# A graph kernel on one core: the source product moves from the node loop to the edge stage, and ranks are counted in two streams

## The chip, the cores and the metric

The kernel runs on one core of one Trainium2 chip. The metric is the device time of one execution in microseconds. Before the change three timed runs gave 3591.85, 3592.36 and 3597.19 us, median 3592.36 us.

## The reference

One graph layer over 50000 nodes of 256 fp32 features and 75000 edges: 12500 random pairs in both directions and one loop per node, sorted by the second index. Cut to what matters:

```python
h    = concat(x[row], x[col])                 # row = src, col = dst
msgs = silu(h @ W1.T + b1) @ W2.T + b2
agg  = segment_sum(msgs, row) / (count(row) + 1e-8)
gi, gh = agg @ w_ih.T + b_ih, x @ w_hh.T + b_hh
r = sigmoid(i_r + h_r); z = sigmoid(i_z + h_z); n = tanh(i_n + r * h_n)
x_new = (1 - z) * n + z * x
out  = layernorm(x + gamma * layernorm(x_new) + beta)
```

`W1` has a half for the source node and one for the destination node. So `x[row] @ W1a.T + x[col] @ W1b.T + b1` can be made from two products per node, the source product and the destination product, which the edges then pick up.

## The kernel before

Products in fp32 are split: a matrix is a high part in float32r (ACT copies it, rounded) and a low part, the rest (DVE subtracts). A split product is three products, high x high, high x low and low x high, of two matmuls each, as 256 features are two chunks of 128 (`KC`): six matmuls. Nodes go in 391 tiles of 128 rows (`NT`).

**Setup** (to 38 us): weights are loaded, transposed and split; the edges are loaded as 128 x 586, and a column of 128 edges is the unit. `tile_i` is the node tile of each edge's source. Two columns are a pair (293 pairs).

**Edge stage** (38 to 813 us). `macro_steps` walks over 98 macro steps, each of four node tiles and three pairs (the last of three tiles and two pairs). Per node tile: PE transposes x (L381), ACT makes its high part (`high`, L457) and DVE the low part (`low`, L524), PE makes the destination product onto a bank that already holds b1 (`product`, L391), ACT evacuates it (`evacuate`, L473), and SP stores four tiles at once to `xb_rows` in HBM (`store`, L354). Per pair, PE counts for each edge how many earlier edges have the same node tile: DVE makes a one-hot of the tile for both columns (`onehots`, L509), PE multiplies it with `tri` (edges before it in its own column), `rest` (what the last column still lacks) and `ones16` (the other column) into two rank banks, six matmuls of 392 columns per pair (`ranks`, L397), and DVE reads each edge's rank out of the banks (`read_ranks`, L517). From rank and tile DVE makes an index into a table (`indices`, L539: `rank << 9 | tile`), and POOL scatters the edges' payload (lane and destination) into this table in HBM, one indirect DMA per column, six per macro step (L583). ACT copies the payload for it (`payload`, L480), and before that waits until the scatters of two macro steps earlier have landed. Every engine runs its list of these stages in a fixed order, which is written out in its `step`.

At the end of the stage PE makes `wc`, the product of W2 and w_ih, and DVE takes the largest count per tile; if no tile has more than 256 edges (`FAST` = 2 rounds of 128), the fast path of the node loop is taken. It is taken here.

**Node loop** (from about 829 us). `run` gives each engine a list of (offset, stage) pairs; in iteration c an engine does its stages in the order of the list, each for tile c + offset. The loop is unrolled six times (`XS`). Per tile:

- PE, in this order: `spread_sources(c)`, four matmuls that give each edge its source's product (L906, L907); `transpose_mean(c-1)` (L926); `hidden_gates(c)` and `input_gates(c-1)`; `source_product(c+1)`, six matmuls of 256 columns (L872) into the bank `b_a`; `sum_messages(c)` (L917, L918); `transposes(c+2)`; `hidden_candidate(c)` (L896 and L872). The last waits for `cand_in_done` of tile c-1.
- DVE: 21 stages, among them, in order, `add_destinations(c)` (L1055), `mean_low(c-1)` (L1041), then shift, statistics, gates, select, new state, x low part, `norm_gamma`, `reset_gate(c-1)` (L1071), `candidate_input(c-1)` (L1078), `number(c)` (L1113), `source_low(c+1)` (L1083), `inverse`, `add_beta` (L1136), `residual`.
- ACT: `mean_high(c-1)` (L961), x high part, copy of the selection, two SiLU for the messages, second norm, gates, `source_high(c+1)` (L1008), candidate, `scale_sum(c)`.
- POOL: two gathers of destination rows (L1220), the messages' low part (L1233), small norm arithmetic, a difference.
- SP: the load of x four tiles ahead (L832) and the store of the output five tiles behind (L836).

## Time and profile before

| | before |
|---|---|
| median of the timed runs | 3592.36 us |
| profiled execution, its own time | 3598.29 us |
| its span | 3596.6 us |
| PE busy | 3464.2 us (96%) |
| DVE busy | 3199.6 us (89%) |
| POOL busy | 2647.2 us (74%) |
| ACT busy | 2216.7 us (62%) |
| PE's share of the chain that ended last | 76% |
| HBM traffic | 208.78 MB read, 103.22 MB written |

PE is TensorE, DVE VectorE, ACT ScalarE, POOL GpSimd, SP SyncE; PEld is TensorE's weight load, which overlaps its matmuls. An operation's duration includes the time in which the next one is already started, so the cadence, from start to start, is shorter than the duration. Idle time "<-" names what ended it.

### The profile page before, as it was taken

What the parts mean: (1) busy time and instruction counts of PE and PEld (TensorE: products, weight loads), DVE (VectorE), ACT (ScalarE), POOL (GpSimd) and SP (SyncE); (2) the same over time, 40 slices, a digit from 0 to 9 for tenths busy, and PEclk for the clock granted to TensorE, in tenths of its full rate; (3) what the DMA queues carried; (4) which work ended last, traced back from release to release, by engine and by line L of the source; (5) the groups of instructions that cost most, each with busy time, mean ns of one, the idle gap of its engine ahead of it and who ended that gap; (6) DMA issues with size and microseconds to landing.
All of it is one profiled execution on the core that took longest, in us unless ns stands there. A gap on an engine that the chain in (4) does not pass through costs nothing.

```text
span 3596.6 us, 90585 instructions
## 1 busy us (share of the span) xinstructions
PE 3464.2 (96%) x23720; PEld 3071.5 (85%) x23721; DVE 3199.6 (89%) x10586; ACT 2216.7 (62%) x5589; POOL 2647.2 (74%) x3189
## 2 busy tenths in 40 slices
PE   6999999988999999999999999999999999999998
PEld 5777777767999999999999999999999999999997
DVE  6888888776999999999999999999999999999998
ACT  3555555545666666666666666666666666666665
POOL 4777777775777777777777777777777777777775
PEclk9999999998999999999999999999999999999999
DMA  4333333332222222222222222222222222222221
GB/s 130 136 135 135 135 135 135 134 112 70 76 76 73 73 76 76 74 75 73 76 76 74 72 76 76 74 73 74 76 75 74 73 75 76 74 74 73 76 76 55
DMA packets 200734, 312.60 MB, mean 87 GB/s; under 512 B 47542, under 2 KB 149718, under 8 KB 200696
## 3 DMA queue, kind: packets, MB, share of 16 engines
q1 hardware_dynamic: 144408, 209.29, 17.3%
q0 software_dynamic: 56288, 102.89, 10.2%
q8 instruction: 14, 0.23, 0.0%
q14 instruction: 24, 0.20, 0.0%
HBM read 208.78 MB, written 103.22 MB: 87 GB/s over the span
## 4 chain that ended last, share of the span: by engine, by line
PE 76%; DVE 1%; issue 0%; POOL 0%; ACT 0%; DMA 0%; SPq 0%; DVEq 0%; POOLq 0%; ACTq 0%
PE bank L872 53%; PE bank L926 4%; PE bank L918 3%; PE bank L917 3%; PE bank L906 3%; PE bank L932 2%; PE bank L907 2%; PE bank L861 2%; PE bank L896 2%; PE bank L934 1%; PE bank L863 1%; DVE sb_pre L1055 0%; DVE sb_xn L1094 0%; DVE sb_stats L1099 0%; DVE sb_cand_in L1078 0%
## 5 line engine op out<-in xcount | busy, mean ns | idle before, releaser
L1220 POOL DMA_INDIRECT sb_got<-xb_rows,sb_slot x782 | 777.3, 994 | 196.2 <-issue 193.1
L1233 POOL TENSOR_TENSOR sb_msg_l<-sb_msg,sb_msg_h 128x512 fp32r<-128x512 f32 x391 | 572.5, 1464 | 217.5 <-ACT sb_msg L977 209.4
L872 PE MATMUL bank<-sb_whh,sb_xh 128*128 128x512 f32 (+1 forms) x3128 | 706.2, 348 | 0.0
L583 POOL DMA_INDIRECT edge_table<-sb_pay,sb_index x586 | 577.2, 985 | 165.3 <-issue 116.9
L872 PE MATMUL bank<-sb_wc,sb_mh 128*128 128x512 f32 (+1 forms) x3128 | 679.4, 340 | 0.0
L872 PEld LDWEIGHTS bank<-sb_wc,sb_mh 128*128 128x128 f32 x3128 | 509.2, 189 | 72.7
L872 PEld LDWEIGHTS bank<-sb_whh,sb_xh 128*128 128x128 f32 x3128 | 477.6, 190 | 35.4
L872 PE MATMUL bank<-sb_wc,sb_ml 128*128 128x512 f32 (+1 forms) x1564 | 399.6, 336 | 0.0
L961 ACT ACTIVATE sb_mh<-bank 128x384 fp32r<-128x384 f32 x391 | 192.4, 492 | 334.9 <-PE bank L926 334.9
L872 PE MATMUL bank<-sb_whh,sb_xl 128*128 128x512 f32 (+1 forms) x1564 | 396.7, 335 | 0.0
L1008 ACT ACTIVATE sb_ah<-bank 128x256 fp32r<-128x256 f32 x391 | 150.2, 384 | 366.8 <-PE bank L872 366.8
L391 PE MATMUL bank<-sb_w1b,sb_xt_high 128*128 128x256 f32 x1564 | 298.4, 312 | 57.0 <-DVE sb_xt_low L524 56.9
L1227 POOL TENSOR_TENSOR sb_diff<-sb_xs,sb_cand 128x256 f32<-128x256 f32 x391 | 290.0, 742 | 70.8 <-ACT sb_cand L1002 70.2
L391 PEld LDWEIGHTS bank<-sb_w1b,sb_xt_high 128*128 128x128 f32 x1564 | 225.8, 189 | 98.8 <-DVE sb_xt_low L524 78.9
L1253 POOL TENSOR_TENSOR sb_rstd<-sb_arg,sb_columns 128x2 f32<-128x2 f32 (+1 forms) x393 | 284.6, 724 | 30.7
L473 ACT ACTIVATE sb_rows<-bank 128x256 f32<-128x256 f32 x391 | 149.2, 382 | 255.8 <-PE bank L391 254.6
L517 DVE CUSTOM_DVE_ANT_0 sb_scratch<-bank,sb_onehot 128x392 f16<-128x392 f32 x586 | 305.0, 557 | 0.3 <-PE bank L397 0.3
L1136 DVE TENSOR_TENSOR sb_xbeta<-sb_xs,sb_beta_b 128x256 f32<-128x256 f32 x391 | 304.1, 778 | 0.1
L872 PEld LDWEIGHTS bank<-sb_wc,sb_ml 128*128 128x128 f32 x1564 | 266.7, 188 | 33.9
L872 PEld LDWEIGHTS bank<-sb_whh,sb_xl 128*128 128x128 f32 x1564 | 265.3, 188 | 35.2
L1013 ACT ACTIVATE sb_mean<-bank,sb_inv 128x256 f32<-128x256 f32 x391 | 186.1, 476 | 173.4 <-DVE sb_inv L1118 172.9
L1055 DVE TENSOR_TENSOR sb_pre<-bank,sb_got 128x512 f32<-128x512 f32 x391 | 270.5, 692 | 19.2 <-PE bank L907 3.0
(145 smaller groups left out, 9817.8 us busy)
## 6 DMA issues: line engine op xcount, KB each, us to landing
sb_xs<-in_x_dram SPq DMA_DIRECT2D x390, 128.0 KB, 2.0
out_dram<-sb_out_sb SPq DMA_DIRECT2D x390, 128.0 KB, 1.7
sb_x<-in_x_dram SPq DMA_DIRECT2D x97, 512.0 KB
xb_rows<-sb_rows SPq DMA_DIRECT2D x97, 512.0 KB
sb_got<-xb_rows,sb_slot POOLq DMA_INDIRECT x782, 2.9
edge_table<-sb_pay,sb_index POOLq DMA_INDIRECT x586
sb_whh_raw<-in_L_gnn_w_hh_dram SPq DMA_DIRECT2D x1, 768.0 KB, 12.5
sb_wih_raw<-in_L_gnn_w_ih_dram SPq DMA_DIRECT2D x1, 768.0 KB, 14.1
```

Source lines behind the costliest of these rows:

```text
L391: last = nc.tensor.matmul(row_bank[q % 2][:, 0:D], xt[:, q % 2, d, :], w[:, d, :], start=False, stop=(n == 5), skip_group_check=True)
L517: nc.vector.tensor_tensor_reduce(out=scratch[:, half, :], in0=rank_bank[half][:, 0:NW], in1=onehot[:, q, half, :], scale=1.0, scalar=0.0, ...
L583: pool.indirect_dma_start(table, bass.IndirectOffsetOnAxis(ap=index[:, c % 2, n:n + 1], axis=0), pay[:, c % 2, n:n + 1], None, bounds_chec ...
L872: mm = nc.tensor.matmul(bank, left(k), right[:, k, a:z], start=first and n == 0, stop=last and n == 5)
L961: nc.scalar.activation(mh[:, c % 2, :], b_mean[:, 0:3 * P], ACT.Copy).then_inc(S["mh_done"], 1)
L1013: nc.scalar.activation(mean[:, c % 2, 0:D], b_sum[:, 0:D], ACT.Copy, scale=inv[:, 1, c % 2:c % 2 + 1]).then_inc(S["mean_ready"], 1)
L1055: nc.vector.tensor_tensor(pre[:, c % 2, :], b_pre[:, :], got[:, c % 3, :], ALU.add).then_inc(S["pre_ready"], 1)
L1136: nc.vector.tensor_tensor(xbeta[:, c % 3, :], xs[:, c % XS, :], beta_b[:, :], ALU.add).then_inc(S["xbeta_done"], 1)
L1220: pool.indirect_dma_start(got[:, c % 3, r * D:(r + 1) * D], None, xb_rows, bass.IndirectOffsetOnAxis(ap=slot[:, (c // GROUP) % 2, r, c % G ...
L1227: nc.gpsimd.tensor_tensor(diff[:, c % 2, :], xs[:, c % XS, :], cand[:, c % 2, :], ALU.subtract).then_inc(S["diff_done"], 1)
L1233: nc.gpsimd.tensor_tensor(msg_l[:, c % 2, :, :], msg[:, :, :], msg_h[:, c % 2, :, 0:D].bitcast(F32), ALU.subtract).then_inc(S["msg_l_done" ...
L1253: nc.gpsimd.tensor_tensor(rstd[:, c % 3, k], arg[:, c % 3, k], columns[:, 0:2][:, k], ALU.pow).then_inc(S["rstd_done"], 1)
```

## The change

- The source product of every node tile is made in the edge stage, in `product`, right behind the destination product and from the same split x: six more matmuls per tile into `a_bank` (banks 6 and 7). ACT makes its high part (`source_high`), DVE its low part (`source_low`), both into `parts`, and SP stores them to a new tensor `xa_rows` in HBM, 1 MB per macro step. `high` now waits for the source product of two tiles back (`amm_done`).
- In the node loop `source_product`, `source_high`, `source_low` and the bank `b_a` go. SP loads the two parts of tile c+2 (`load_parts`, 256 KB, three buffers), and `spread_sources` waits for that load.
- Ranks are counted in two streams, one for the first columns of the pairs and one for the second. Each rank bank belongs to one stream and needs only `rest` and `tri`: four matmuls per pair. The table index is `rank << 10 | odd << 9 | tile`, so the streams take alternate rows of the table. The number of rounds is made from twice the larger count of the two streams, with two more operations on 392 elements on DVE at the end of the stage.

```diff
+RS = ES + 1
...
+AS = 3
...
+        xa_rows = nc.dram_tensor("xa_rows", [N, 2, D], F32, kind="Internal").ap()
...
-                    nc.vector.tensor_copy(tile_f[:, :], tile_i[:, :])
-                    dve.wait_ge(prep, 2)
+                    nc.vector.tensor_copy(tile_f[:, :], tile_i[:, :]).then_inc(prep, 1)
+                    dve.wait_ge(prep, 3)
+                    odd = tile_i[:, 0:EC].rearrange("p (c h) -> p c h", h=2)[:, :, 1]
+                    nc.vector.tensor_scalar(odd, odd, TW, None, ALU.bitwise_or)
...
+                        parts_out, np_, nq = node_rows(xa_rows.rearrange("n h d -> n (h d)"), u, c)
+                        sp.wait_ge(al2_done, 2 * MT * u + (MT * c + tiles_of(c)))
+                        sp.dma_start(parts_out, parts[0:np_, c % 2, 0:nq, :, :].rearrange("p q h d -> p q (h d)").bitcast(F32)).then_inc(a_stored[c % 2], 16)
...
+                        if k >= 2:
+                            pe.wait_ge(al2_done, 2 * MT * u + (k - 1))
+                        n = 0
+                        for xt, w in ((xt_high, w1a[0]), (xt_high, w1a[1]), (xt_low, w1a[0])):
+                            for d in range(KC):
+                                last = nc.tensor.matmul(a_bank[q % 2][:, 0:D], xt[:, q % 2, d, :], w[:, d, :], start=(n == 0), stop=(n == 5))
+                                n += 1
+                        last.then_inc(amm_done, 1)
...
                     def ranks(u, c, q):
 
-
                         g = MP * c + q
                         first = g == 0
-                        if not first:
-                            pe.wait_ge(rank_read[0], 2 * MP * u + g)
-                            count(0, rest, q - 1, 0)
-                            count(0, ones16, q - 1, 1)
-                        pe.wait_ge(onehot_ready, 2 * MP * u + (g + 1))
-                        count(0, tri, q, 0, first, True).then_inc(rank_mm[0], 1)
-                        if not first:
-                            pe.wait_ge(rank_read[1], 2 * MP * u + g)
-                            count(1, rest, q - 1, 1)
-                        count(1, ones16, q, 0, first)
-                        count(1, tri, q, 1, False, True).then_inc(rank_mm[1], 1)
+                        for half in range(2):
+                            if first:
+                                pe.wait_ge(onehot_ready, 1)
+                            else:
+                                pe.wait_ge(rank_read[half], 2 * MP * u + g)
+                                count(half, rest, q - 1, half)
+                                pe.wait_ge(onehot_ready, 2 * MP * u + (g + 1))
+                            count(half, tri, q, half, first, True).then_inc(rank_mm[half], 1)
 
                     def step(u, c):
                         for q in range(tiles_of(c)):
...
-                            act.wait_ge(rowmm_done, 2 * MT * u + (k - 1))
+                            act.wait_ge(amm_done, 2 * MT * u + (k - 1))
...
+                    def source_high(u, c, q):
+                        k = MT * c + q
+                        act.wait_ge(amm_done, 2 * MT * u + (k + 1))
+                        if q == 0 and c >= 2:
+                            act.wait_ge(a_stored[c % 2], 16 * u + 16 * (c // 2))
+                        nc.scalar.activation(parts[:, c % 2, q, 0, :], a_bank[q % 2][:, 0:D], ACT.Copy).then_inc(ah2_done, 1)
...
+                    def source_low(u, c, q):
+                        k = MT * c + q
+                        dve.wait_ge(ah2_done, 2 * MT * u + (k + 1))
+                        nc.vector.tensor_tensor(parts[:, c % 2, q, 1, :], a_bank[q % 2][:, 0:D], parts[:, c % 2, q, 0, :].bitcast(F32),
+                                                ALU.subtract).then_inc(al2_done, 1)
...
-                        nc.vector.scalar_tensor_tensor(out=index[:, c % 2, 0:b], in0=rank_i[:, c % 2, 0:b], scalar=ES,
+                        nc.vector.scalar_tensor_tensor(out=index[:, c % 2, 0:b], in0=rank_i[:, c % 2, 0:b], scalar=RS,
...
+                            if q >= 1:
+                                source_low(u, c, q - 1)
+                            elif c >= 1:
+                                source_low(u, c - 1, MT - 1)
...
+                    def load_parts(u, c):
+                        if c >= AS:
+                            sp.wait_ge(S["pre_done"], XS * u + (c - AS + 1))
+                        sp.dma_start(part[0:rows_of(c), c % AS, :, :].rearrange("p h d -> p (h d)").bitcast(F32),
+                                     tile_rows(xa_rows.rearrange("n h d -> n (h d)"), u, c)).then_inc(a_loaded[c % AS], 16)
...
-                        run(sp, ((LOAD, load), (STORE, store)), -LOAD, NT - STORE)
+                        run(sp, ((LOAD, load), (LOAD_PARTS, load_parts), (STORE, store)), -LOAD, NT - STORE)
...
-                    def source_product(u, c):
+                    def hidden_gates(u, c):
                         pe.wait_ge(S["xl_done"], XS * u + (c + 1))
-                        if c >= 1:
-                            pe.wait_ge(S["a_ready"], XS * u + c)
-                        split_product(b_a[:, 0:D], *x_parts(c), w1a, 0, D, True, True).then_inc(S["a_done"], 1)
-
-                    def hidden_gates(u, c):
                         if c >= 2:
                             pe.wait_ge(S["trz_done"], XS * u + (c - 1))
                         split_product(b_rz[c % 2][:, :], *x_parts(c), whh, 0, 2 * D, True, False)
 
                     def hidden_candidate(u, c):
+                        pe.wait_ge(S["xl_done"], XS * u + (c + 1))
                         if c >= 1:
                             pe.wait_ge(S["cand_in_done"], XS * u + c)
...
                     def spread_sources(u, c):
 
-                        pe.wait_ge(S["a_ready"], XS * u + (c + 1))
+                        pe.wait_ge(a_loaded[c % AS], 16 * (XS // AS) * u + 16 * (c // AS + 1))
                         pe.wait_ge(S["selt_copied"], XS * u + (c + 1))
                         if c >= 1:
                             pe.wait_ge(S["pre_ready"], XS * u + c)
                         for r in range(FAST):
-                            nc.tensor.matmul(b_pre[:, r * D:(r + 1) * D], sel_t[:, c % 3, r * P:(r + 1) * P], ah[:, c % 2, :], start=True, stop=False)
-                            last = nc.tensor.matmul(b_pre[:, r * D:(r + 1) * D], sel_t[:, c % 3, r * P:(r + 1) * P], al[:, c % 2, :], start=False, stop=True)
+                            nc.tensor.matmul(b_pre[:, r * D:(r + 1) * D], sel_t[:, c % 3, r * P:(r + 1) * P], part[:, c % AS, 0, :], start=True, stop=False)
+                            last = nc.tensor.matmul(b_pre[:, r * D:(r + 1) * D], sel_t[:, c % 3, r * P:(r + 1) * P], part[:, c % AS, 1, :], start=False, stop=True)
                         last.then_inc(S["pre_done"], 1)
...
-                        run(pe, ((0, spread_sources), (-1, transpose_mean), (0, hidden_gates), (-1, input_gates), (1, source_product), (0, sum_messages),
+                        run(pe, ((0, spread_sources), (-1, transpose_mean), (0, hidden_gates), (-1, input_gates), (0, sum_messages),
...
-                    def source_high(u, c):
-                        act.wait_ge(S["a_done"], XS * u + (c + 1))
-                        if c >= 2:
-                            act.wait_ge(S["pre_done"], XS * u + (c - 1))
-                        nc.scalar.activation(ah[:, c % 2, :], b_a[:, 0:D], ACT.Copy).then_inc(S["ah_done"], 1)
...
-                    def source_low(u, c):
-                        dve.wait_ge(S["ah_done"], XS * u + (c + 1))
-                        nc.vector.tensor_tensor(al[:, c % 2, :], b_a[:, 0:D], ah[:, c % 2, :].bitcast(F32), ALU.subtract).then_inc(S["a_ready"], 1)
...
-                                  (-1, reset_gate), (-1, candidate_input), (0, number), (1, source_low), (0, inverse),
+                                  (-1, reset_gate), (-1, candidate_input), (0, number), (0, inverse),
```

## Rows read from the trace of the kernel before

**Rows 1.** Busy time by stage: stretch, its length, busy us and count per engine, granted clock, DMA share.

```profile
37.78:795.00 757.22, 690.62 (x4879) 540.53 (x4879) 614.05 (x2343) 384.90 (x1266) 587.25 (x674) 1.00 0.39 134
...
850.00:3570.00 2720.00, 2718.80 (x18555) 2486.78 (x18554) 2538.20 (x8114) 1797.18 (x4251) 2020.19 (x2447) 1.00 0.25 74
```

**Rows 2.** Timeline of PE in the node loop: start us, duration us, instruction, count.

```profile
2000.78 0.64 PE L872 MATMUL bank<-sb_w1a,sb_xh 128*128 128x256 f32 x4
...
2001.48 0.28 PE L917 MATMUL bank<-sb_msg_h,sb_sel 128*128 128x258 f32 x1
```

**Rows 3.** Timeline of all engines in the node loop, the ring's instructions.

```profile
2002.24 0.19 PEld L896 LDWEIGHTS bank<-sb_hn_bias,sb_ones 128*128 128x128 f32 x1
...
2004.15 0.49 ACT L961 ACTIVATE sb_mh<-bank 128x384 fp32r<-128x384 f32 x1 [0.85 <-PE bank L926]
...
2004.68 0.42 DVE L1041 TENSOR_TENSOR sb_ml<-bank,sb_mh 128x256 fp32r<-128x256 f32 x1 [0.16 <-ACT sb_mh L961]
...
2006.32 1.48 POOL L1233 TENSOR_TENSOR sb_msg_l<-sb_msg,sb_msg_h 128x512 fp32r<-128x512 f32 x1 [0.69 <-ACT sb_msg L977]
...
2008.53 0.42 DVE L1078 SCALAR_TENSOR_TENSOR sb_cand_in<-sb_u_sb,bank 128x256 f32<-128x256 f32 x1
...
2009.28 0.19 PEld L896 LDWEIGHTS bank<-sb_hn_bias,sb_ones 128*128 128x128 f32 x1
```

**Rows 4.** Waits, 1000 to 3400 us: total us, times, longest; last row a group.

```profile
DVE sb_mean L1113 <- PE bank L918: 79.4, 338, 0.2
...
DVE sb_ml L1041 <- ACT sb_mh L961: 27.1, 169, 0.2
...
L1083 DVE TENSOR_TENSOR sb_al<-bank,sb_ah 128x256 fp32r<-128x256 f32 x341 | 141.4, 415 | 0.0
```

**Rows 5.** Groups and waits, 100 to 780 us: count, busy us, mean ns, idle before.

```profile
L583 POOL DMA_INDIRECT edge_table<-sb_pay,sb_index x524 | 516.3, 985 | 147.3 <-issue 101.0 <-DVE sb_index L539 23.7 <-ACT sb_pay L480 22.6
...
ACT sb_pay L480 <- DMA edge_table<-sb_pay,sb_index: 105.8, 85, 3.6
...
PE bank L391 <- DVE sb_xt_low L524: 51.7, 82, 3.0
```

**Rows 6.** Timeline of PE in the edge stage, one pair step.

```profile
401.18 0.38 PE L381 MATMUL bank<-sb_ident,sb_x 128*128 128x128 f32 x2
401.45 0.34 PE L397 MATMUL bank<-sb_onehot,sb_rest 128*128 128x392 f16 x1
...
402.29 0.33 PE L397 MATMUL bank<-sb_onehot,sb_tri 128*128 128x392 f16 x1
...
403.16 0.38 PE L381 MATMUL bank<-sb_ident,sb_x 128*128 128x128 f32 x2
```

**Rows 7.** Timeline of DVE, ACT and POOL in the same stretch.

```profile
401.79 0.55 DVE L509 TENSOR_SCALAR sb_onehot<-sb_tiles,sb_tile_f 128x392 f16<-128x392 f16 x2
...
402.26 0.42 DVE L524 TENSOR_TENSOR sb_xt_low<-bank,sb_xt_high 128x256 fp32r<-128x256 f32 x1
...
402.59 0.56 DVE L517 CUSTOM_DVE_ANT_0 sb_scratch<-bank,sb_onehot 128x392 f16<-128x392 f32 x1
...
403.36 0.38 ACT L473 ACTIVATE sb_rows<-bank 128x256 f32<-128x256 f32 x1 [1.04 <-PE bank L391]
...
403.56 0.75 DVE L509 TENSOR_SCALAR sb_onehot<-sb_tiles,sb_tile_f 128x392 f16<-128x392 f16 x2
...
403.95 0.22 POOL L581 COPY sb_index_all<-sb_index 128x6 int32 x1
```

**Rows 8.** Timeline between the stages.

```profile
797.11 0.40 PE L391 MATMUL bank<-sb_w1b,sb_xt_low 128*128 128x256 f32 x2
...
806.26 0.97 POOL L583 DMA_INDIRECT edge_table<-sb_pay,sb_index  x1 [0.30 <-issue]
812.71 0.82 SPq L676 DMA_DIRECT2D sb_raw<-edge_table  x2
```

**Rows 9.** DMA queues, 100 to 780 us: packets, MB, share of 16 engines.

```profile
q1 hardware_dynamic: 25111, 91.40, 37.2%
```

More of the change, by code:

```diff
@@ L286, in build @@
         high2_done = sem("high2_done")
+        amm_done = sem("amm_done")
+        ah2_done = sem("ah2_done")
+        al2_done = sem("al2_done")
+        a_stored = [sem(f"a_stored{n}") for n in range(2)]
         low2_done = sem("low2_done")
@@ L433, in _ @@
                     product(0, MACROS - 1, LAST_MT - 1)
-                    pe.wait_ge(rank_read[0], PAIRS)
-                    count(0, rest, LAST_MP - 1, 0)
-                    count(0, ones16, LAST_MP - 1, 1, False, True).then_inc(counts_done, 1)
+                    for half in range(2):
+                        pe.wait_ge(rank_read[half], PAIRS)
+                        last = count(half, rest, LAST_MP - 1, half, False, True)
+                    last.then_inc(counts_done, 1)
                     pe.wait_ge(late_loaded, 64)
+                    pe.wait_ge(al2_done, NT)
                     for n, bank in enumerate(wc_bank):
-                        if n == 2:
-                            pe.wait_ge(low2_done, NT)
                         for half in range(2):
```

58 lines of the change are left out of this document (35 added, 23 removed).

## The prediction

> **What bounds the kernel now.** I read the busy time by stage first; it splits the run in two [rows 1]. In the node loop (850 to 3570 us) PE is busy 2718.8 of 2720 us, and one tile takes 2009.28 - 2002.24 = 7.04 us (two successive weight loads of one line [rows 3]); I use 7.03, which is the count of 341.5 such loads in 2400 us. DVE is busy 2538.2 / 2720 = 93% there. In the edge stage (38 to 795 us) PE is busy only 91%, and the bound is POOL: 524 scatters in 680 us, each (516.3 + 147.3) / 524 = 1.27 us with its gap [rows 5]. Six of them and a copy make 7.8 us, and a macro step (4 node tiles, 3 edge pairs) takes 680 / 87.3 = 7.79 us. The back-pressure is visible: ACT waits 105.8 us in `payload` for scatters to land, 85 times, and through ACT and DVE it reaches PE (51.7 us before the products) [rows 5]. So the node loop pays for every matmul, while the edge stage has PE time to spare.
>
> **Node loop, what goes.** `source_product` starts at 2000.78 and the next group at 2001.48 [rows 2]: 0.70 us of PE. PE alone would then need 7.03 - 0.70 = 6.33 us per tile. ACT loses `source_high`, DVE loses `source_low` (415 ns, of which some 0.33 us are its own, as its operations overlap by about 0.08) [rows 4]. I looked for what is late next. DVE waits 79.4 us for PE in `number` and 27.1 us for ACT in `mean_low` over 341 tiles [rows 4], 0.31 us per tile, and its busy time is 0.93 x 7.03 = 6.56. Without `source_low` it needs about 6.23 us: not a bound by itself, but nearly level with PE. What matters is therefore the ring through both. The rows follow it [rows 3]:
>
> - PE: weight load of `hidden_candidate` at 2002.24, then its seven matmuls, four of `spread_sources`, three of `transpose_mean`, until ACT starts `mean_high` at 2004.15: 1.91 us.
> - ACT to DVE: `mean_low` starts at 2004.68: 0.53 us.
> - DVE, in its fixed order through twelve more operations to the end of `candidate_input`: 2008.53 + 0.42 = 2008.95: 4.27 us.
> - `hidden_candidate` of the next tile waits for exactly that (`cand_in_done`), handover about 0.03 us (as from the end of `mean_high` to `mean_low`: 2004.64 to 2004.68).
>
> The ring is 1.91 + 0.53 + 4.27 + 0.03 = 6.74 us, and neither `source_product` nor `source_low` lies on it. Today it has 2009.28 - 2008.95 = 0.33 us of slack. It repeats: in 20 tiles from 1500 us on, the DVE stretch is 4.25 to 4.28 us and the slack 0.27 to 0.33. So PE will stand before `hidden_candidate`, and the tile falls to 6.75, not to 6.33. The message path just fits beside it: `message_low` ends at 2006.32 + 1.48 = 2007.80 [rows 3], and `sum_messages`, which started at 2001.48 [rows 2], would start at 2001.48 + 7.03 - 0.70 = 2007.81. A wait of 0.1 us there comes out of the 0.4 us that PE has over. Saving: 391 x (7.03 - 6.75) = 109.5 us. Bounds: 6.70 to 6.90 (129 to 51 us), the upper end if DVE operations that POOL lengthens fall worse than now.
>
> `load_parts` adds one SP issue of 256 KB per tile. It is issued two tiles (13 us) ahead behind an x load that lands in 2.0 us; it stands before the store of tile c-5 on SP, and its own wait (a spread three tiles back) is over by then. Nothing waits for it: 0, and up to 0.05 us per tile if gathers land later. PE will idle 0.4 us per tile; in the edge stage it idles 9% at a granted clock of 1.00 [rows 1], so I charge nothing for the clock.
>
> **Edge stage, what comes.** On PE a pair step runs from the transposes at 401.18 to those at 403.16: 0.27 us transposes, six counts at (402.29 - 401.45) / 5 = 0.167 us each, 0.70 us product [rows 6], 1.94 to 1.98 us. The macro step without waits is 3 x 1.94 + 0.92 = 6.74 us, and waits fill it to 7.79. The change adds 4 x 0.70 us and removes 3 x 2 x 0.167: 6.74 + 2.80 - 1.00 = 8.54 us. PE overtakes POOL (7.8) and becomes the bound.
>
> DVE gets a fourth kind of work per tile, and it waits in order: `source_low` of tile q-1 stands behind product q-1 and ACT's copy. From the start of the next transposes [rows 6, 7]: 0.20 us until a finished product releases ACT (403.16 to 403.36), 0.41 copy and handover, 0.34 `source_low`, 0.47 one-hots (401.79 to 402.26), 0.33 `low`, 0.97 both rank reads (402.59 to 403.56), 0.11 until the second is released: 2.83 us. A pair step of PE will be 0.24 + 4 x 0.167 + 2 x 0.70 = 2.30 us, so PE wants that rank for the second stream's `rest` at 2.30 + 0.24 + 0.33 = 2.87. In most steps it just fits. In the first step of a macro `indices` (0.11) comes in between: 0.1 us late. POOL's index copy falls on the one-hots of the same step, since it starts when the index is there; in the trace such a pair takes 0.75 instead of 0.55 us (copy at 403.95) [rows 7], another 0.2 where they meet. The GPSIMD Engine Reference of the Trainium skill (section Specifications) states that GpSimd shares its SBUF interfaces with VectorE and contends with VectorE instructions in a 2-port mode or with two SBUF inputs. Were that hit certain in every macro step, it would take 8.85 us and the run 15 us more than my sum; where it never meets, 8.64.
>
> I take 8.70 us per macro, between 8.54 (PE alone) and 9.1 (all pair steps late by 0.2). Then PE ends the stage at 37.8 + 97.75 x 8.70 = 888.2 instead of 797.5: +90.7 us.
>
> The DMA engines carry 91.4 / 87.3 = 1.05 MB per macro now at 37.2% of their time [rows 9], so 361 GB/s at full use; with 1.05 MB more in 8.7 us they are at two thirds. `parts` has two buffers and its store a whole macro step: hidden, and a wait before `source_high` if it were not. The scatters' landing is no longer urgent, since POOL has 0.9 us per macro over.
>
> **Between the stages.** POOL's last scatter starts 8.8 us after PE's last product (797.51 to 806.26) and the stage ends at 812.7 [rows 8]. With no backlog POOL will finish about 5 us after PE, so the stage ends some 5 us nearer to it: -5. The two added 392-wide operations for the counts, and the last parts store, lie beside the scatters. The first tile no longer makes its source product: -1. In the setup DVE gets one more operation on the odd edge columns and a wait, while PE still transposes weights there: 0 to +0.5, I take 0. The new table layout (two rows per rank) scatters and gathers as many entries as before: 0, as long as no tile has more than 128 edges in one stream; the mean is 75000 / 391 / 2 = 96, so I give the slow path no chance. Bounds together: -9 to +5.5.
>
> **Sum.** The profiled execution took 3598.3 us (span 3596.6): 3598.3 + 90.7 - 5 - 1 - 109.5 = 3573.5. The median of the timed runs is 5.9 us lower, so 3568.
>
> **Rivals.**
> 1. PE stays the bound in the node loop (6.33 us per tile). For: PE is 100% busy now and waits for no one. Against: the ring of 6.74. Time: 3568 - 391 x 0.42 = 3404. Chance 0.07.
> 2. Slower: the in-order wait of DVE for `source_low` binds all three pair steps of the edge stage. The loop spans two steps: 2.83 us, then 0.33 counts and 1.40 product, 4.57 for 2 x 2.30. There is almost no slack, so every long one-hot pair (+0.2), `indices` (+0.1) and a late first half (+0.33) is paid. At 5.2 per two steps the macro takes 3 x 2.6 + 1.64 = 9.44 and the run 3568 + 97.75 x 0.74 = 3640. It decides from where the edge stage costs what the node loop gives: 7.77 + (109.5 + 6) / 97.75 = 8.95 us per macro. Against: DVE is busy 81% now [rows 1] and the added 4 x 0.34 us bring it to 7.7 of 8.7. Chance of a clear loss 0.17.
> 3. Transfers bind the edge stage: below 230 GB/s sustained the macro takes 9.1 us, 3568 + 39 = 3607. Against: the two thirds above. Chance 0.05.
> 4. In between: macro 8.85 to 9.0, or the tile at 6.80, and gain and loss cancel within 0.2%: 0.11.
>
> My forecast, a gain of 8 to 50 us, has 0.60. "Faster by over 0.2%" (about 7 us, what a measurement of this kernel can tell) is 0.60 + 0.07 = 0.67; within 0.2% 0.13; slower 0.20. Range 3530 to 3625: below it is rival 1, above it the worse part of rival 2.
>
> **What would show it.** In the changed profile: the node loop at 6.75 us per tile, PE 94% busy there, its idle time before the weight load of `hidden_candidate`, released by DVE's `candidate_input`; DVE's wait in `number` gone. In the edge stage: 8.7 us per macro, ACT's wait in `payload` gone, POOL with gaps, PE waiting for rank reads. I am wrong if PE waits for the parts' loads, if a scatter or x load holds the edge stage, or if the node loop's ring opens somewhere that the present slack hides.

## The result and the profile after

The changed kernel takes 3646.76 us (median of three runs, 3645.96 to 3648.38), the kernel before 3592.36 beside it: a ratio of 1.0148, with a 95% interval of 1.0125 to 1.0171. It is slower by 1.5%. The forecast was 3568, range 3530 to 3625: wrong in its sign, and the time lies outside the range.

The profiled execution took 3645.96 us, its span is 3644.2, 47.6 longer than before. One row splits this. The load of the edge table by SP closes the edge stage; it stood at 812.71 before [rows 8] (operation, duration shortest/median/longest, first and last start):

```profile
L723 SPq DMA_DIRECT2D sb_raw<-edge_table x2: 372/398/425, 914.5 to 915.0; - x2
```

| | before | after | difference | predicted |
|---|---|---|---|---|
| to the end of the edge stage, us | 812.7 | 914.5 | +101.8 | +85.7 |
| from there to the end, us | 2783.9 | 2729.7 | -54.2 | -110.5 |
| macro step of the edge stage (mean), us | 7.77 | 8.84 | +1.07 | 8.70 |
| node tile (mean), us | 7.034 | 6.890 | -0.144 | 6.75 |

The macro step is, here and below, the time from 37.8 us to the end of the last destination product, over 97.75 steps, as in the forecast.

The edge stage cost 16 us more than forecast, and the node loop gave back half of what it should: 56 us less. The second is the larger error.

Busy time by stage of the kernel after (stretch, its length, busy us and count of PE, PEld, DVE, ACT and POOL, granted clock, DMA share, GB/s), which answers to [rows 1]:

```profile
37.78:900.00 862.22, 854.15 (x6626) 761.47 (x6627) 739.68 (x2730) 527.39 (x1657) 586.49 (x676) 1.00 0.66 235
950.00:3570.00 2620.00, 2550.18 (x15976) 2222.97 (x15975) 2446.38 (x7602) 1626.50 (x3800) 1987.97 (x2409) 1.00 0.37 114
```

In the edge stage PE is busy 99% (91% before): it is the bound, as forecast, and the DMA share is the two thirds of the working. In the node loop PE has dropped from 100 to 97% (the forecast had 94%), DVE has stayed at 93%, the granted clock is 1.00. No engine is full there, which fits a ring through several of them: a cycle of operations, each waiting for the one before it, that takes one tile to go round. The chain of work that ended last changed in the same way; PE had 76% of it before:

```profile
DVE 35%; PE 24%; issue 11%; ACT 3%; DVEq 1%; POOL 0%; DMA 0%; SPq 0%; ACTq 0%; POOLq 0%
```

The ring of the kernel after, from the timeline of all engines, which answers to [rows 3] (L944 is `hidden_candidate`, L1009 `mean_high`, L1082 `mean_low`, L1119 `candidate_input`):

```profile
2004.08 0.42 DVE L1119 SCALAR_TENSOR_TENSOR sb_cand_in<-sb_u_sb,bank 128x256 f32<-128x256 f32 x1
...
2004.62 0.19 PEld L944 LDWEIGHTS bank<-sb_hn_bias,sb_ones 128*128 128x128 f32 x1 [0.33 <-issue]
2004.65 0.35 PE L944 MATMUL bank<-sb_hn_bias,sb_ones 128*128 128x256 f32 x1 [0.18 <-DVE sb_cand_in L1119]
...
2006.55 0.49 ACT L1009 ACTIVATE sb_mh<-bank 128x384 fp32r<-128x384 f32 x1 [1.20 <-PE bank L974]
...
2007.07 0.43 DVE L1082 TENSOR_TENSOR sb_ml<-bank,sb_mh 128x256 fp32r<-128x256 f32 x1
...
2010.95 0.42 DVE L1119 SCALAR_TENSOR_TENSOR sb_cand_in<-sb_u_sb,bank 128x256 f32<-128x256 f32 x1
...
2011.48 0.19 PEld L944 LDWEIGHTS bank<-sb_hn_bias,sb_ones 128*128 128x128 f32 x1 [0.33 <-issue]
```

From weight load to weight load it is 6.86 us, in four pieces that close without slack: 1.93 to `mean_high`, 0.52 to `mean_low`, 4.30 to the end of `candidate_input` (2010.95 + 0.42 = 2011.37), and 0.11 until PE's weight load. Over 20 tiles the means are 1.945, 0.525, 4.28 and 0.118. The forecast had 1.91, 0.53, 4.27 and 0.03. The last piece is the one that is most off. The waits of 1300 to 3400 us (total, times, longest) show where PE stands:

```profile
PEld bank L944 <- issue: 96.7, 305, 1.4
DVE sb_pre L1096 <- PE bank L955: 67.9, 305, 0.3
...
PE bank L944 <- DVE sb_cand_in L1119: 45.4, 251, 1.2
```

All 305 weight loads of `hidden_candidate` have 0.32 us of idle time ahead of them. "issue" means that the view names no releaser, yet the matmul behind them names `candidate_input`. DVE's wait in `number` (79.4 us before [rows 4]) is gone; it waits in `add_destinations` (L1096) instead, once PE's `spread_sources` is late, which lies within the first piece of the ring.

The edge stage, 100 to 780 us, which answers to [rows 5]:

```profile
POOL sb_index_all L629 <- DVE sb_index L577: 57.0, 76, 1.2
PEld bank L423 <- DVE sb_rank L549: 37.3, 112, 0.6
DVE sb_onehot L541 <- issue: 8.7, 19, 0.5
```

POOL now waits for its indices, and ACT's wait in `payload` for landed scatters is gone. PE waits for rank reads. Besides, DVE stands 19 times before a one-hot with no releaser, once in four macro steps, which is where the unrolled loop jumps. The same wait stood in the trace of the kernel before, over the same stretch, where POOL's pace hid it:

```profile
DVE sb_onehot L509 <- issue: 9.6, 21, 0.5
```

The timeline of one such place (answers to [rows 6, 7]):

```profile
400.51 0.56 DVE L541 TENSOR_SCALAR sb_onehot<-sb_tiles,sb_tile_f 128x392 f16<-128x392 f16 x2 [0.46 <-issue]
...
401.23 0.38 PE L399 MATMUL bank<-sb_ident,sb_x 128*128 128x128 f32 x2
...
401.94 0.34 PE L423 MATMUL bank<-sb_onehot,sb_rest 128*128 128x392 f16 x1 [0.33 <-DVE sb_rank L549]
...
404.18 0.38 PE L399 MATMUL bank<-sb_ident,sb_x 128*128 128x128 f32 x2
```

This pair step takes 404.18 - 401.23 = 2.95 us, the next ones on PE 2.30 (as forecast), 1.65 (the tile without a pair), 2.30, and 2.56 for the first one of the next macro step. The macro steps, from index to index, run 8.75, 8.72, 8.66 and 9.27 us, again and again.

The lengthening of the one-hots by POOL's index copy, which the forecast priced at up to 8.85 us per macro step, did not come. From 100 to 780 us the copy lies beside a pair of one-hots 57 times, and all 57 pairs take 0.55 or 0.56 us:

```profile
409.32 0.55 DVE L541 TENSOR_SCALAR sb_onehot<-sb_tiles,sb_tile_f 128x392 f16<-128x392 f16 x2
409.51 0.19 POOL L629 COPY sb_index_all<-sb_index 128x6 int32 x1 [1.22 <-DVE sb_index L577]
```

The longer pairs of this trace (0.67 us at 402.61) stand beside a scatter, and in the kernel before every pair beside the copy had a scatter beside it as well. What lengthens them stays open.

### The profile page after: what moved, and what is told of

The parts are those of the page before. It is cut to its first block, busy times and chain, and to the rows that moved or that the text cites. A ratio compares the mean times of both kernels' runs of the same rounds, so it can differ in the third digit from the quotient of the medians.

```text
span 3644.2 us, 90992 instructions
## 1 busy us (share of the span) xinstructions
PE 3501.0 (96%) x23135; PEld 3064.8 (84%) x23136; DVE 3276.4 (90%) x10590; ACT 2215.3 (61%) x5589; POOL 2643.1 (73%) x3189
## 4 chain that ended last, share of the span: by engine, by line
DVE 35%; PE 24%; issue 11%; ACT 3%; DVEq 1%; POOL 0%; DMA 0%; SPq 0%; ACTq 0%; POOLq 0%
PE bank L924 11%; DVE sb_g_sb L1166 6%; DVE sb_cand_in L1119 4%; DVE sb_stats L1136 4%; DVE sb_u_sb L1112 4%; PE bank L944 4%; DVE sb_stats L1186 3%; DVE sb_xn L1131 3%; ACT sb_mh L1009 3%; PE bank L955 3%; PE bank L954 3%; PE bank L974 2%; DVE sb_pre L1096 2%; DVE sb_sel L1104 2%; DVE sb_shift L1205 2%
## 5 line engine op out<-in xcount | busy, mean ns | idle before, releaser
L924 PE MATMUL bank<-sb_whh,sb_xh 128*128 128x512 f32 (+1 forms) x3128 | 710.0, 349 | 0.0
L924 PE MATMUL bank<-sb_wc,sb_mh 128*128 128x512 f32 (+1 forms) x3128 | 680.9, 339 | 0.0
L924 PEld LDWEIGHTS bank<-sb_wc,sb_mh 128*128 128x128 f32 x3128 | 507.6, 188 | 74.4
L924 PEld LDWEIGHTS bank<-sb_whh,sb_xh 128*128 128x128 f32 x3128 | 479.3, 189 | 36.1
L1009 ACT ACTIVATE sb_mh<-bank 128x384 fp32r<-128x384 f32 x391 | 192.7, 493 | 478.1 <-PE bank L974 478.1
L1050 ACT ACTIVATE sb_cand<-sb_cand_in 128x256 f32<-128x256 f32 x391 | 163.2, 417 | 485.1 <-DVE sb_cand_in L1119 485.1
L924 PE MATMUL bank<-sb_wc,sb_ml 128*128 128x512 f32 (+1 forms) x1564 | 401.9, 338 | 0.0
L924 PE MATMUL bank<-sb_whh,sb_xl 128*128 128x512 f32 (+1 forms) x1564 | 401.0, 337 | 0.0
L1181 DVE SCALAR_TENSOR_TENSOR sb_o_sb<-sb_g_sb,sb_rstd,sb_xbeta 128x256 f32<-128x256 f32 x391 | 374.7, 958 | 0.1
L1096 DVE TENSOR_TENSOR sb_pre<-bank,sb_got 128x512 f32<-128x512 f32 x391 | 270.5, 692 | 93.4 <-PE bank L955 93.4
L1264 POOL TENSOR_TENSOR sb_diff<-sb_xs,sb_cand 128x256 f32<-128x256 f32 x391 | 297.9, 762 | 77.0 <-ACT sb_cand L1050 75.5
L924 PEld LDWEIGHTS bank<-sb_wc,sb_ml 128*128 128x128 f32 x1564 | 266.9, 188 | 36.6
L924 PEld LDWEIGHTS bank<-sb_whh,sb_xl 128*128 128x128 f32 x1564 | 267.3, 188 | 33.3
L1032 ACT ACTIVATE sb_trz<-bank 128x512 f32<-128x512 f32 x391 | 234.1, 599 | 61.7 <-PE bank L924 55.8
L562 DVE TENSOR_TENSOR sb_parts<-bank,sb_parts 128x256 fp32r<-128x256 f32 x391 | 165.9, 424 | 114.0 <-ACT sb_parts L502 105.3
```

What stands on the lines that cost most here:

```text
L924: mm = nc.tensor.matmul(bank, left(k), right[:, k, a:z], start=first and n == 0, stop=last and n == 5)
L1009: nc.scalar.activation(mh[:, c % 2, :], b_mean[:, 0:3 * P], ACT.Copy).then_inc(S["mh_done"], 1)
L1032: nc.scalar.activation(trz[:, c % 2, :], b_rz[c % 2][:, :], ACT.Tanh, scale=0.5).then_inc(S["trz_done"], 1)
L1096: nc.vector.tensor_tensor(pre[:, c % 2, :], b_pre[:, :], got[:, c % 3, :], ALU.add).then_inc(S["pre_ready"], 1)
L1181: nc.vector.scalar_tensor_tensor(out=o_sb[:, c % 3, :], in0=g_sb[:, c % 2, :], scalar=rstd[:, c % 3, 0:1], in1=xbeta[:, c % 3, :], op0=ALU ...
L1264: nc.gpsimd.tensor_tensor(diff[:, c % 2, :], xs[:, c % XS, :], cand[:, c % 2, :], ALU.subtract).then_inc(S["diff_done"], 1)
```

## The experiments

Theory 1: the node loop is bound by the ring, and the step that failed is the handover from `candidate_input` to `hidden_candidate`. In the changed kernel that stage has two waits in a row, as `xl_done` moved into it from `source_product`. Theory 2: it is something else (the added loads, DVE or a second ring). For the edge stage the question is how much of 8.84 is PE's own work, and how much DVE's order. "Edge end" below is the start of the edge table's load, "node part" the rest of the span. After each ratio stands its 95% interval. The kernel before took 3599.2, 3597.3, 3597.5 and 3597.1 us in the four series.

**The handover.** `one_wait` waits for x's low part no more in `hidden_candidate`; `hidden_gates` of the same tile, which stands ahead of it in PE's list, has waited for it already.

```diff
 def hidden_candidate(u, c):
-    pe.wait_ge(S["xl_done"], XS * u + (c + 1))
     if c >= 1:
         pe.wait_ge(S["cand_in_done"], XS * u + c)
```

> The changed kernel without the wait for xl_done that the change put ahead of cand_in_done in hidden_candidate (hidden_gates of the same tile has waited for it already). In the changed kernel the weight load of hidden_candidate comes 0.115 us after candidate_input ends, against the 0.03 that the prediction took. Theory 1 (two waits in a row make the handover dear): the handover falls to 0.03-0.06, the tile from 6.87 to 6.80-6.82, 3617 to 3627 us. Theory 2 (the handover is what a PE that really stands still needs): no change, 3647 us.

It took 3618.91 us, ratio 1.0056 (1.0039 to 1.0073). The edge end is unchanged (914.5), the node part fell by 25.6 to 2704.1 us, and the mean tile from 6.890 to 6.825. The place on the timeline (L943 is here what L944 is above, L1118 what L1119 is):

```profile
2000.86 0.42 DVE L1118 SCALAR_TENSOR_TENSOR sb_cand_in<-sb_u_sb,bank 128x256 f32<-128x256 f32 x1
...
2001.34 0.19 PEld L943 LDWEIGHTS bank<-sb_hn_bias,sb_ones 128*128 128x128 f32 x1 [0.24 <-DVE sb_cand_in L1118]
2001.34 0.39 PE L943 MATMUL bank<-sb_hn_bias,sb_ones 128*128 128x256 f32 x1
```

The handover is now 2001.34 - 2001.28 = 0.06 us (mean 0.055, before this edit 0.118), and the view names the releaser. The semaphore whose wait was removed had long been reached, so the 0.063 us are the price of a second wait as such, in a place where the instruction behind it is on the ring. The Trainium skill (Perfetto Trace Analysis, section Identifying Dependency Chains) says that an instruction that waits on several engines may have separate semaphore instructions inserted ahead of it; the vanished "issue" gap agrees.

**The ring itself.** `two_banks` gives `b_n` two banks in turn, so that `hidden_candidate` waits for the `candidate_input` of one tile earlier.

```diff
-b_pre, b_sum, b_mean, b_n = banks[2:6]
+b_pre, b_sum, b_mean = banks[2:5]
+b_n = banks[5:7]
...
-        if c >= 1:
-            pe.wait_ge(S["cand_in_done"], XS * u + c)
+        if c >= 2:
+            pe.wait_ge(S["cand_in_done"], XS * u + (c - 1))
```

(and `b_n[c % 2]` for `b_n` in all six places.)

> The changed kernel with the candidate's products in two alternating banks, the second being the bank that the source product gave up; hidden_candidate then waits for candidate_input of one tile earlier. Ring theory (PE, mean_high, mean_low, DVE to candidate_input, PE sets the tile): the ring opens, and the tile falls to what PE (6.33) or DVE (6.42 busy) need, 6.45 to 6.55 us; 3647 - 391 x 0.37 = 3502 us, range 3490 to 3530. Rival (DVE by itself, or the loads, set the tile): stays at 6.87, 3647 us.

3544.2 us, ratio 0.9853 (0.9836 to 0.9869): 1.5% faster than the kernel before. Node part 2627.0, 102.7 us less than in the changed kernel. The ring was the bound. The expectation's 3502 us (3490 to 3530) was too low all the same: the tile came down to 6.63 us and not to 6.45 to 6.55. Busy time from 1000 to 3000 us:

```profile
1000.00:3000.00 2000.00, 1982.42 (x12684) 1755.62 (x12683) 1943.32 (x6040) 1293.56 (x3020) 1556.56 (x1913) 1.00 0.39 119
```

PE is busy 99% and DVE 97% now; most tiles take 6.51 to 6.61 us, some 7.4, with a mean of 6.63. From 1300 to 3400 us DVE has no wait left that the view lists, while PE still waits, before `sum_messages` (L966) and for ACT's mean:

```profile
PEld bank L966 <- issue: 19.9, 88, 1.5
PEld bank L975 <- ACT sb_mean L1056: 18.2, 22, 0.8
```

This makes DVE the likelier next bound. It isn't shown: the chain of work that ended last goes mostly through PE (62% of the whole run), and no run takes work from either engine here.

**DVE's place in the ring.** `select_late` moves `select`, which lies between `mean_low` and `candidate_input` in DVE's list, to its end and makes it one tile further ahead. This takes an operation out of the 4.28 us stretch.

```diff
-(2, select), (-2, new_state)
+(-2, new_state)
...
-(-3, residual)), -2, NT + 5)
+(-3, residual), (3, select)), -3, NT + 5)
```

> The changed kernel with DVE's select moved out of the ring: from between mean_low and candidate_input to the end of DVE's list, one tile further ahead. DVE's work stays the same. Ring theory: the ring loses the 0.30 us of the two select operations, the tile falls to about 6.57, 3647 - 117 = 3530 us. Rival (DVE's own work sets the tile): 3647 us.

3640.85 us, ratio 1.0118 (1.0101 to 1.0135), node part 2723.9: 5.8 us less, where theory 1 had promised far more. That expectation fell. DVE's waits say why:

```profile
DVE sb_u_sb L1112 <- PE bank L924: 47.2, 252, 0.2
```

DVE now waits in `reset_gate` for PE's products with `wc` (L924), 252 times, where it had not waited at all. So there is, as I read it, a second ring beside the first, of nearly the same length: PE's `input_gates` to `reset_gate`, `candidate_input`, then `hidden_candidate`, `spread_sources`, `transpose_mean`, `hidden_gates` and `input_gates` again. It doesn't pass through the stretch that was shortened. Both rings contain the wait of `hidden_candidate` for `candidate_input`, which is why `one_wait` and `two_banks` helped and this did not.

**The loads of the parts.** `no_parts_load` loads the parts for the first three tiles only and uses them for all tiles, so its output is not that of the layer.

```diff
 def load_parts(u, c):
     if c >= AS:
-        sp.wait_ge(S["pre_done"], XS * u + (c - AS + 1))
+        return
...
-pe.wait_ge(a_loaded[c % AS], 16 * (XS // AS) * u + 16 * (c // AS + 1))
+pe.wait_ge(a_loaded[c % AS], 16)
```

> The changed kernel that loads the parts of the source product for the first three tiles only, and uses these for all tiles, so that 99 MB of loads are left out of the node loop. Ring theory: tile stays at 6.87, 3647 us within 5. Rival (the loads delay gathers, other transfers or SP): the tile falls by 0.05 us or more, below 3627 us.

3648.71 us, ratio 1.0137 (1.012 to 1.0154), node part 2731.7: no gain. The 102 MB that the loads bring in cost nothing.

**The ranks alone.** `ranks_only` is the kernel before with the two rank streams (the new `ranks`, index and count code of the diff) and nothing else.

```diff
-    count(0, ones16, q - 1, 1)
...
-count(1, ones16, q, 0, first)
-count(1, tri, q, 1, False, True).then_inc(rank_mm[1], 1)
+for half in range(2):
...
+        count(half, rest, q - 1, half)
...
+    count(half, tri, q, half, first, True).then_inc(rank_mm[half], 1)
```

> The kernel before with the second part of the change alone: two rank streams, four matmuls of 392 columns per pair, the table laid out for them. The source product stays in the node loop. Theory (POOL's scatters bind the edge stage, six to 7.79 us per macro step): the 98 us of PE work that go were covered, 0, the time of before within 3 us. Rival (PE's waits in the edge stage are its own): up to 1 us per macro step, 98 us less.

3614.72 us, ratio 1.0048 (1.0031 to 1.0064). The edge end did not move (812.9), as POOL binds there. But the node part, whose code is the same, rose by 16.8 to 2800.7, its tile from 7.03 to 7.08. Neither theory had that.

**What the ranks save behind the source product.** `six_matmuls` is the changed kernel with the old six counts per pair.

```diff
-for half in range(2):
-    ...
-        count(half, rest, q - 1, half)
-    count(half, tri, q, half, first, True).then_inc(rank_mm[half], 1)
+count(0, rest, q - 1, 0)
+count(0, ones16, q - 1, 1)
+count(0, tri, q, 0, first, True).then_inc(rank_mm[0], 1)
+...
```

> The changed kernel with the first part of the change alone: the source product in the edge stage, but ranks as before, six matmuls per pair. Theory (PE binds the edge stage once the product is there): PE needs 6.74 + 2.80 = 9.54 us per macro step against 8.83 measured with four, 69 to 98 us more than the changed kernel, 3716 to 3745 us. Rival (DVE's order, with the wait for source_low, binds): within 20 us of the changed kernel.

3713.45 us, ratio 1.0324 (1.0307 to 1.0341), macro step 9.56 us. The forecast's arithmetic for PE alone is 6.74 + 4 x 0.70 = 9.54 here, and PE is busy 719.90 of the 720 us from 60 to 780. So the streams are worth 66.7 us in the changed kernel (3713.45 - 3646.76), and only 0.72 of their 1.00 us per macro step reach the stage: the rest goes into the waits that the changed kernel has and this one has not.

**DVE's order in the edge stage.** `low_later` makes `source_low` one tile later and ahead of the rank reads, so that it never waits for the copy just made.

```diff
+if q >= 2:
+    source_low(u, c, q - 2)
+elif c >= 1:
+    source_low(u, c - 1, MT - 2 + q)
 if q < pairs_of(c):
     read_ranks(u, c, q)
-if q >= 1:
-    source_low(u, c, q - 1)
-elif c >= 1:
-    source_low(u, c - 1, MT - 1)
```

> The changed kernel with the edge stage's source_low one node tile later and ahead of the rank reads in DVE's order, so that DVE doesn't stand still for the newest source product. In the changed kernel PE's pair steps are 2.30 us but the one after the index step, 2.56 to 2.59, and 2.95 where the loop of four macro steps jumps back. Theory (this is DVE's rank read coming late behind source_low): these go, macro step 8.83 to 8.55-8.65, 3619 to 3630 us. Rival (something in PE's own stream, or the transfers): 3647 us.

3614.93 us, ratio 1.0051 (1.0034 to 1.0068), edge end 886.4 instead of 914.5, node part 2 us less than before the edit. The macro step is 8.56 us on the mean, 8.55 in the ordinary ones and 8.59 at the jump. Busy time from 60 to 780 us, PE first:

```profile
60.00:780.00 720.00, 720.00 (x5725) 661.16 (x5724) 652.50 (x2356) 455.95 (x1432) 509.86 (x590) 1.00 0.70 246
```

PE is busy all the time, and its own work is within 0.02 us the 8.54 of the forecast. The 0.28 us more in the changed kernel, 28 us of the run, come from DVE, which reaches the ranks late because it stands in line for `source_low`.

**The jump.** `unroll8` and `unroll2` unroll the changed kernel's edge stage over eight and two macro steps instead of four.

```diff
-MACROS_UNROLL = 4
+MACROS_UNROLL = 8
```

> The changed kernel with the edge stage's loop unrolled over eight macro steps instead of four. Every fourth macro step takes 9.27 us instead of 8.65 to 8.75. Theory (the jump back of the loop costs it, hidden behind POOL before): half of the jumps go, 12 x 0.55 = 6 to 7 us less, 3640 us; in the trace only every eighth macro step is long. Rival (the period of four is that of buffers or of transfers): 3647 us, still every fourth.

> The changed kernel with the edge stage's loop unrolled over two macro steps. With eight, the body was fetched anew at each jump (the instruction queue's packets went from 25 to 78, 3.5 to 5 us per jump); that test couldn't price the jump of the body of four. Theory (a jump by itself costs 0.55 us on DVE's path): 24 jumps more, 10 to 14 us, 3657 to 3661 us, every second macro step long. Rival (also the body of four pays a fetch, that of two does not): shorter than 3647 us.

`unroll2` took 3661.17 us, ratio 1.0177 (1.0162 to 1.0193), edge end 930.6: some 24 more jumps cost 16.1 us, 0.67 each, a little over the 10 to 14 us expected. `unroll8` should have saved 6 to 7 us and took 3674.3, ratio 1.0215 (1.0198 to 1.0232), edge end 945.3. Within its body the macro steps are the usual 8.7 us, but at each jump there is one of 11.8 to 13.8. Its timeline there, and its row for the instruction queue (packets, MB, share), which in the changed kernel has 25 packets and 0.20 MB:

```profile
338.90 0.58 DVE L541 TENSOR_SCALAR sb_onehot<-sb_tiles,sb_tile_f 128x392 f16<-128x392 f16 x2 [3.36 <-issue]
```

```profile
q14 instruction: 78, 0.64, 0.1%
```

DVE stands 3.36 us with no releaser, and 53 more packets of instructions are fetched. `unroll2`, with twice the jumps of the changed kernel, has only 21 such packets. So it is the longer body, and not the jump as such, that is fetched anew; which engine's instructions these packets carry the row does not tell. The Trainium skill (Runtime: NRT & Kernel Launch, section Instruction fetch mechanics) states that a taken branch whose target is outside the window of instructions held forces a fetch of it before execution goes on. These rows agree. The macro steps at the jumps, 11.8 to 13.8 us, put 3 to 5 us on each, as against 0.55 for a jump in the changed kernel.

**Placement.** To find what `ranks_only` paid in the node loop, `placebo` adds to the kernel before nothing but the declaration of the row that the change needs, unused.

```diff
 rounds_i = sb("rounds_i", [P, 1], I32)
+tile_rows_i = sb("tile_rows_i", [1, NW], I32)
```

> The kernel before with one thing added: the tile tile_rows_i (one row of 392 integers, 1568 bytes) that the change allocates, not used by any instruction. It moves every later tile in SBUF. In ranks_only the edge stage took the same time as before, but the node loop, whose instructions are the same, went from 7.03 to 7.07 us per tile, all in the gaps of PE's 256-column matmuls. Theory (where the tiles lie makes it): 7.07 again, 13 to 18 us slower. Rival (the data of the two streams, or the place of the code, makes it): the time of before.

3613.46 us, ratio 1.0045 (1.0031 to 1.0059), node part 2798.9: +15.0 us for a tile that no instruction touches. It shifts all tiles behind it by 1568 bytes. Among them are `xh`, `xl`, `ah`, `al`, `sel_t` and the parts of the mean, whose addresses in the compiled program were multiples of 64 bytes and now leave a remainder of 32; for a few, such as `xs` and `msg_l`, it is the other way round. `placebo_even` declares 1600 bytes instead (400 columns), which keeps the remainder at 0; `after_even` does the same in the changed kernel.

```diff
-tile_rows_i = sb("tile_rows_i", [1, NW], I32)
+tile_rows_i = sb("tile_rows_i", [1, 400], I32)
```

> The kernel before with an unused row of 1600 bytes a partition ahead of the node loop's tiles. The earlier placebo had 1568 bytes there, which puts xh, xl, ah, al, the selection and the mean's parts at addresses with remainder 32 by 64, where the kernel before has them at remainder 0; it took +16 us. With 1600 bytes they are at remainder 0 again, though just as far from where they were. Theory (the remainder by 64 is what costs): ratio 1.000, node tile 7.028, median about 3597. Rival (any shift costs, or the time depends on something else in the layout): +10 to +20 us, ratio 1.003 to 1.006, node tile about 7.07.

> The changed kernel with its row of counts padded to 1600 bytes, so that the tiles behind it start at addresses with remainder 0 by 64, as in the kernel before. Theory: the stretch on PE from hidden_candidate to the mean, 1.915 us in the changed kernel and 1.892 before, goes back by 0.023, and PE's other gaps on the ring by up to 0.02 more: node tile 6.875 to between 6.83 and 6.855, the whole 8 to 17 us below the changed kernel, some 3632 to 3640 beside a kernel before of 3597. Edge stage unchanged (macro step 8.82). Rival (the ring of the changed kernel has slack on PE's side, so its placement costs nothing): unchanged, 3646 to 3650.

`placebo_even` took 3600.86 us, ratio 1.001 (1.0001 to 1.0019), and its node part is 2784.0, the 2783.9 of the kernel before. Its edge end is 2.5 us later, at 815.2, for which I have no cause. Busy time from 1000 to 3000 us, first of `placebo`, then of `placebo_even`:

```profile
1000.00:3000.00 2000.00, 1999.11 (x13577) 1825.85 (x13575) 1866.32 (x5939) 1312.99 (x3109) 1478.05 (x1791) 1.00 0.24 74
```

```profile
1000.00:3000.00 2000.00, 1998.93 (x13641) 1829.31 (x13641) 1871.22 (x5969) 1326.66 (x3129) 1487.59 (x1800) 1.00 0.24 75
```

PE is full in both, and gets 13641 matmuls done in the same time instead of 13577. So in the node loop's time the remainder costs and the shift does not, as far as two shifts can tell. `after_even` took 3628.01 us, ratio 1.0085 (1.0071 to 1.0099), which lies wholly below the changed kernel's 1.0148 (1.0125 to 1.0171). The gain is 13.7 us by the profiled spans and some 23 by the two ratios. In the spans the node part fell by 8.1 (mean tile 6.890 to 6.867), and the edge end by 5.6 (macro step 8.84 to 8.78). In two points the theory missed. The gain in the node loop is not in PE's stretch (over 20 tiles 1.916 us and now 1.920 from its first matmul) but in DVE's (4.288 to 4.259), and the edge stage, where PE now binds, gained too. Which of the shifted tiles does it, and by what mechanism, stays open.

**Together.** `banks_and_low` takes `one_wait`, `two_banks` and `low_later` at once; `banks_low_even` adds the 400 columns.

```diff
+b_n = banks[5:7]
...
-    pe.wait_ge(S["xl_done"], XS * u + (c + 1))
...
+    source_low(u, c, q - 2)
```

> The changed kernel with all three edits that helped: one wait in hidden_candidate, two banks for the candidate, source_low one tile later. Theory (edge stage bound by PE at 8.54 us per macro step, node loop by DVE at about 6.55 to 6.6 us): two_banks' time less the 28 to 32 us of low_later, 3512 to 3516 us, 2.3% faster than before. Rival (the one wait still counts with two banks): up to 20 us less.

> The version with the bank in two halves of time, the second wait taken out and source_low one tile later (3522 us), with the same padding. Its node loop is bound by DVE (97% busy), so by theory PE's placement gains little there: 0 to 6 us, 3516 to 3522. Rival (the placement also costs DVE or the ring): 8 to 20 us less, 3502 to 3514.

3521.95 us, ratio 0.9791 (0.9778 to 0.9805), 6 us above the range expected, and 3506.07 us, ratio 0.975 (0.9737 to 0.9764). The second beats the kernel before by 2.5%. Of the even placement's 16 us (5.9 in the spans of the profiled executions; the five executions of each kernel spread over 12 us), the profile finds 9.0 in the edge stage (886.2 to 877.2, macro step 8.56 to 8.47), and none in the node part (2624.0 and 2627.1), where DVE no longer waits. The size is that of the rival; the place is the one that neither had named. Busy time of `banks_low_even`:

```profile
60.00:780.00 720.00, 720.00 (x5798) 657.73 (x5797) 661.38 (x2389) 459.98 (x1450) 518.95 (x598) 1.00 0.72 249
1000.00:3000.00 2000.00, 1975.06 (x12657) 1746.05 (x12657) 1939.52 (x6027) 1288.80 (x3013) 1561.47 (x1908) 1.00 0.39 119
```

## Why the prediction was wrong

**The ring was the right bound, with two pieces mis-sized.** The forecast named the ring through PE, ACT and DVE, the place where PE would stand, and the end of DVE's wait in `number`; all of this is in the profile after, though PE is busy 97% of the node loop and not 94%. The forecast's tile was 6.75 us and the mean measured is 6.890: 0.14 x 391 = 55 of the 56 us that the node part lacks. Two terms of the ring account for most of it:

- "Handover about 0.03 us", taken from `mean_high` to `mean_low`. It measured 0.118, which is 34 us over 391 tiles and the largest error of the forecast; 0.063 of it are the second wait (`one_wait`, 25.6 us). The diff shows that wait: `hidden_candidate` gained `pe.wait_ge(S["xl_done"], ...)`. I had counted it as nothing, as its semaphore is long reached. The rest of the gap, 0.055 against 0.03, is what DVE to PE costs with one wait.
- "1.91 us" for PE's stretch became 1.945, another 14 us. `placebo` and `placebo_even` have this too: over 20 tiles from 1500 us on it is 1.92 in the kernel before, 1.955 and 1.957 in them, though the tile of the second is back at 7.03. So an added row alone lengthens this stretch, at either remainder; by what, stays open.

With DVE's 4.28 for 4.27 the four pieces sum to 6.868. The remaining 0.02 are longer tiles: from 1000 to 3400 us one in six takes 6.90 to 6.93, and four take about 8.

The even placement gives 8.1 us of the 56 back. That is not in addition to the pieces above; it lies within DVE's stretch.

**Bounds per term, but one direction.** The tile's bounds were 6.70 to 6.90, the macro step's 8.54 to 9.1, and both results lie inside. Yet both fell to the bad side. At 6.890 and 8.84 us the forecast's own sum is 3598.3 + 97.75 x 1.07 - 5 - 1 - 391 x 0.144 = 3640.6, or 3635 for the median, above its range's end of 3625. The range had been set as if errors of the two stages would cancel.

**The edge stage.** PE's work of 8.54 us per macro step was right to 0.02 (`low_later` 8.56, `six_matmuls` 9.56 for 9.54). What failed is that the sum of the macro step had no term for the jump of the unrolled loop: 0.55 us in every fourth macro step, 0.14 per step, which is the whole of 8.84 against 8.70 and 14 of the 16 us. The trace of the kernel before shows DVE's stop at the jump (9.6 us, 21 times), but no longer macro step there, as POOL had scatters waiting and set the pace.

The other 0.16 us, "first step of a macro late", came in its size: the three ordinary macro steps have a mean of 8.71. That was in part luck, since the 0.2 us that the index copy was to add to the one-hots came in none of 57 cases. Rival 2, the in-order wait of DVE for `source_low`, had the mechanism: once DVE no longer stands there, the lateness and the jump's 0.55 are both hidden, 28 us together. Its price of 9.44 per macro step was too high, as only the first pair step of each macro is late and not all three; but 8.84 with the node loop's shortfall was enough for a loss. Its point of decision, 8.95, had been worked out with a node loop that gave 109.5 us. At the 54.2 that it gave, with 2.6 between the stages, the point is 7.77 + 56.8 / 97.75 = 8.35, below PE's own 8.54: with this node loop the change could only lose.

**Between the stages.** PE's last destination product ends 104.4 us later and the stage 101.8: -2.6 where -5 was forecast.

**What held.** The loads of the parts are free (`no_parts_load`), the DMA share of the edge stage is two thirds, the clock stayed at 1.00, POOL no longer binds, and the message path fits beside the ring. Rival 1 (PE as the bound, 3404) and rival 3 (transfers, 3607) did not come.

**What no step had.** The change declares one more tile of 1568 bytes. In the kernel before this alone costs 15 to 16 us; in the changed kernel the even placement gives back 14 to 23, 0.4 to 0.6% of the run.

## What to carry to other kernels

When the bound moves from an engine to a ring, every piece of the ring is a first-order term: count the waits of each instruction on it, and take a handover from a row with the same pair of engines and the same number of waits. Then ask what opens the ring (here a second bank, 100 us) rather than what shortens one stretch, since a second ring may run beside it. Where a stage that had slack becomes the bound, price what the slack had hidden, such as the jump of an unrolled loop. Before comparing two versions to half a per cent, see whether they place their tiles at the same remainder by 64 bytes.

## What the runs showed of the hardware

- A second wait, already satisfied, ahead of a matmul on the critical ring cost 0.063 us per tile (`one_wait`, handover 0.118 to 0.055).
- With many tiles at addresses of remainder 32 by 64 instead of 0, the node loop that PE binds took 0.04 us more per tile of 7.03 (`placebo`, +15.0 us), and the one bound by the ring 0.02 more (`after_even`). In the edge stage that PE binds it was 0.09 of 8.56 us per macro step (`banks_low_even`), and nothing that can be seen in that kernel's node loop.
- At a loop's jump DVE stood 0.46 us, and the loop lost 0.55 to 0.67 us where nothing hid it. In a body of eight macro steps DVE stood 3.2 us on average (25.3 us, 8 times, from 100 to 780 us), with 53 more packets of instructions fetched.
- A pair of one-hots on DVE took 0.55 us with a POOL copy of 0.19 us beside it, 57 times of 57. So a copy by itself does not explain the 0.75 us of the kernel before [rows 7].
